# Moving the four chunk-state products of a scan tile into one block on TensorE

### What is the reference?

```python
decay_states = jnp.exp(A_cum[..., -1:] - A_cum)
states = jnp.einsum('bclhn,bhcl,bclhp->bchpn', Bcn, decay_states, Xc)   # a chunk's own state
chunk_decay = jnp.exp(A_cum[..., -1])
def step(carry, inp):
    st, dec = inp
    new = dec[..., None, None] * carry + st
    return (new, carry)
...
init = jnp.zeros((b, NH, P, N), xs.dtype)
_, prev_states = jax.lax.scan(step, init, (states_c, decay_c))
...
Y_off = jnp.einsum('bclhn,bchpn,bhcl->bclhp', Ccn, prev_states, state_decay)   # from carried states
Y = (Y_diag + Y_off).reshape(b, t, NH, P) + D[None, None, :, None] * Xh
```

### What was edited?

The four chunk-state products of a tile are issued in one block, in the order (b, j) = (0, 0), (0, 1), (1, 0), (1, 1), so that the banks `ring[0]` and `ring[1]` alternate; before, two of one j, both into one bank, followed each of the two carried products. The block stands behind the first carried product; the second carried product is now the last of the round. The block waits for both banks (`e2` and `e3` of tile n + 1) and for `x_dec`. The other instructions and their order stay.

```diff
--- before.py
+++ after.py
@@ -575,10 +575,8 @@
                 if CT - 1 in chunks:
                     last.then_inc(s["y_diag"], 1)
 
-            def states(n, q, j, ahead):
-
-                if ahead > 0:
-                    pe.wait_ge(s[f"e{2 + j}"], done(n + 1))
+            def carried(n, q, j):
+
                 if j == 0:
                     pe.wait_ge(s["y_scaled"], done(n, 1))
                     pe.wait_ge(s["state1"], done(n, 2))
@@ -588,11 +586,20 @@
                     last = nc.tensor.matmul(off[:, k, :, j, :], state[:, q, 128 * k:128 * k + 128],
                                             cx[:, q, j].rearrange("p a b -> p (a b)"), start=True, stop=True)
                 last.then_inc(s[f"y_off{j}"], 1)
+
+            def chunk_states(n, q, ahead):
+
+                pe.wait_ge(s["x_dec"], done(n))
+                if ahead > 0:
+                    pe.wait_ge(s["e2"], done(n + 1))
+                    pe.wait_ge(s["e3"], done(n + 1))
                 for b in range(2):
-                    ch, rows = 2 * b + j, slice(CH * (2 * b + j), CH * (2 * b + j) + CH)
-                    last = nc.tensor.matmul(ring[j][NS * b:NS * b + NS, :], bn[rows, q, :], xdec[rows, q, :],
-                                            start=True, stop=True)
-                last.then_inc(s[f"s{j}"], 1)
+                    for j in range(2):
+                        rows = slice(CH * (2 * b + j), CH * (2 * b + j) + CH)
+                        last = nc.tensor.matmul(ring[j][NS * b:NS * b + NS, :], bn[rows, q, :], xdec[rows, q, :],
+                                                start=True, stop=True)
+                        if b == 1:
+                            last.then_inc(s[f"s{j}"], 1)
 
             def project_out(n, q):
 
@@ -623,12 +630,13 @@
                 within_chunks(n, q, (2, 3))
                 if ahead > 0:
                     turn(n + 1, 1 - q)
-                states(n, q, 0, ahead)
+                carried(n, q, 0)
+                chunk_states(n, q, ahead)
                 if ahead > 0:
                     c_times_b(n + 1, 1 - q)
                 if ahead > 1:
                     project_xbc(n + 2, 0)
-                states(n, q, 1, ahead)
+                carried(n, q, 1)
 
             project_xbc(0, 0)
             decay_sums(0, 0, (0, 1), 0)
```

### What did one profiled run look like?

How to read it: one execution, slowest core, us unless ns; L and a number is a source line. 1 busy time by engine, 2 the same in 40 slices (tenths; PEclk the granted TensorE clock), 3 DMA queues, 4 the chain that set the end, 5 groups by cost and what they waited for, 6 DMA issues and landing times. The chain is left out here.

```text
span 1658.8 us, 43050 instructions
## 1 busy us (share of the span) xinstructions
PE 1403.1 (85%) x11690; PEld 1107.7 (67%) x11691; DVE 1088.4 (66%) x4493; ACT 783.0 (47%) x2158; POOL 501.7 (30%) x520
## 2 busy tenths in 40 slices
PE   4758999999999999946767760499999999999797
PEld 3636777777777777733444440488888888888686
DVE  2337888888888888746888872266666666666122
ACT  3536677677677677522323210145454545455011
POOL 6200000000000000013577776444444444444000
PEclk9978999999999999857978875699999999999899
DMA  4213343343343344311332332466566556664685
GB/s 148 85 35 99 125 139 107 116 147 106 108 141 121 108 133 130 105 52 54 101 115 100 109 109 91 150 175 186 180 180 186 176 176 182 180 182 146 230 304 191
DMA packets 126309, 228.32 MB, mean 138 GB/s; under 512 B 38194, under 2 KB 83892, under 8 KB 126132
## 3 DMA queue, kind: packets, MB, share of 16 engines
q1 hardware_dynamic: 69488, 132.92, 25.5%
q0 software_dynamic: 20352, 57.37, 9.4%
q10 hardware_dynamic: 36420, 37.44, 8.4%
HBM read 102.21 MB, written 125.44 MB: 137 GB/s over the span
## 5 line engine op out<-in xcount | busy, mean ns | idle before, releaser
L1564 POOL DMA_INDIRECT y_rows<-p_y,p_to x228 | 218.7, 959 | 263.7 <-ACT p_y L1723 137.0
L1614 PE MATMUL p_y<-p_w,p_hT 88*128 x912 | 234.9, 379 | 0.0
L744 POOL TENSOR_TENSOR small<-small,c_minus_half 128x1 f32<-128x1 f32 x32 | 30.4, 949 | 628.5 <-DVE small L857 628.5
L1358 POOL DMA_INDIRECT x_rows<-row,scatter_to x192 | 188.9, 984 | 99.9 <-issue 56.5
L1697 ACT ACTIVATE p_th<-p_h 128x176 f32<-128x176 f32 x230 | 73.1, 318 | 300.7 <-DVE p_picked L1651 184.6
L1596 PE MATMUL p_h<-p_w,p_xT 128*128 x920 | 191.2, 331 | 12.7 <-issue 4.9
L693 ACT ACTIVATE xbd<-xdt 32x128 f32<-32x128 f32 x512 | 157.1, 307 | 39.6 <-DVE xdt L804 34.1
L1667 DVE SCALAR_TENSOR_TENSOR p_h<-p_th,p_h 128x176 f32<-128x176 f32 x230 | 77.7, 338 | 146.5 <-ACT p_th L1697 145.0
L1596 PEld LDWEIGHTS p_h<-p_w,p_xT 128*128 128x128 f32 x920 | 138.7, 191 | 39.2 <-issue 32.5
L1614 PEld LDWEIGHTS p_y<-p_w,p_hT 88*128 88x128 f32 x912 | 154.9, 190 | 12.4
L758 DVE SCALAR_TENSOR_TENSOR acc<-xw,c_conv_w,acc 128x128 f32<-128x128 f32 x480 | 142.9, 348 | 26.7 <-ACT acc L660 22.2
(11 more groups left out here) (250 smaller groups left out, 2850.3 us busy)
## 6 DMA issues: line engine op xcount, KB each, us to landing
x_rows<-fill SPq DMA_DIRECT2D x128, 479.5 KB, 5.1
p_xe<-x_rows ACTq DMA_DIRECT2D x234, 137.0 KB
p_y<-y_rows SPq DMA_DIRECT2D x32, 768.0 KB, 5.1
p_w<-in_w SPq DMA_DIRECT2D x128, 176.0 KB
p_x<-in_x SPq DMA_DIRECT2D x16, 512.0 KB, 3.8
xin<-in_x SPq DMA_DIRECT2D x32, 128.0 KB, 2.1
out<-p_res ACTq DMA_DIRECT2D x8, 512.0 KB, 3.2
y_rows<-p_y,p_to POOLq DMA_INDIRECT x228
```

The costliest lines, as they stand in the source:

```text
L1358: nc.gpsimd.indirect_dma_start(tok["x_rows"], bass.IndirectOffsetOnAxis(ap=tok["scatter_to"][:, r, t, k:k + 1], axis=0), tok["row"][:, r, ...
L1564: pool.indirect_dma_start(y_rows, bass.IndirectOffsetOnAxis(ap=to[:, q], axis=0), ys[:, q], None)\
L1614: last = nc.tensor.matmul(ps_y[q % 2][:, 0:H], hT[:, q % 2, k * TILE:(k + 1) * TILE], w2[:, bass.ds(buffer, 1), k * H:(k + 1) * H].rearran ...
```

### How fast was the old version?

| | before |
|---|---|
| median of 3 runs | 1661.26 us (1658.83 to 1662.71) |
| profiled execution | 1660.69 us, span 1658.8 us, mean granted TensorE clock 0.925 |
| busy share of the span | PE 85%, PEld 67%, DVE 66%, ACT 47%, POOL 30% |
| 348 to 366 us, one round of the scan, 18.00 us | PE 17.87, PEld 13.77, DVE 15.67, ACT 12.72 us, granted clock 1.00 |

### What was predicted before the run?

TensorE, VectorE and ScalarE, nearly continuous in the scan's 32 tiles, bound it by handing over; state0, gated y and squares leave little to win. 0 to -0.1 us per tile, 0 to -3 us in all, gave 1660.5 us, range 1655 to 1685.

### What happened to the run time?

New time over old: 0.9970, so close to no change.

| | before | changed |
|---|---|---|
| median of 11 runs | 1660.55 us (1657.83 to 1662.71) | 1655.47 us (1652.37 to 1656.08) |
| ratio | | 0.9970, 95% interval 0.9961 to 0.9979 |
| profiled execution | 1660.69 us, span 1658.8 us | 1656.01 us, span 1654.0 us |
| PE busy share of the span | 85% | 83% |
| mean granted TensorE clock | 0.925 | 0.912 |

The kernel became 0.3% faster, 5.1 us by the medians and 4.8 us by the two spans.

What follows compares the result with a forecast made beforehand.

Steps and rivals of the forecast that it cites:

- the three chances: Whole kernel: faster by over 0.2% 0.2, within 0.2% 0.43, slower by over 0.2% 0.37.
- the sum: Scan, 32 tiles: 0 to -0.1 us per tile, 0 to -3 us in all.
- four products on four row strips overlap: Chunk-state products in the scan: four take about 1.0 to 1.1 us where two blocks took 2.0.
- most of the saved 1 us has no way out: Scan tile: some 1 us of TensorE work goes, at most 0.1 to 0.2 us to win before the output projection.
- The second carried product, forecast to stay where it was: Scan tile: starts at 351.18, just behind VectorE's state0 at 351.07; a block no longer than the old pair leaves that.
- The price: Column sums at 357.44 need ScalarE's squares, ending at 357.39, which do not move; 0 to -0.1 us per tile.
- The way to the other side: Chunk-state block overlaps only by twos, takes 2.0 us; VectorE's chain 1 us later, 32 tiles cost 26 to 28 us.

### Why was the prediction right in its mechanism and small in its size?

The main cause: the four chunk-state products of a tile, each on 32 rows of its own in TensorE's array, run in the time of two, and of the 1 us that this takes off TensorE per round, 0.10 us reaches the end. The rounds at full clock went from 18.00 to 17.90 us, 3.1 us over 30 of them, out of 5.1 us by the medians (1660.55 to 1655.47 us, ratio 0.9970, 0.9961 to 0.9979).

The forecast was 1660.5 us, range 1655 to 1685, and "faster by over 0.2%", which came out, had the smallest of the three chances, 0.2. The measured time lies only 0.5 us inside the lower bound, and it is 2 us beyond the 0 to 3 us that the sum allowed; those 2 us no step of the prediction explains (point 5).

1. Forecast: four products on four row strips overlap and take 1.0 to 1.1 us instead of two blocks of 1.0. It was so: 184 records of 613 ns filled 25.0 us instead of 49.4, 1.09 us a tile. All four start within 0.02 us, and the next block 1.02 us behind them. With the products issued in two pairs again, one behind the first carried product and one behind C times B, the kernel took 1680.17 us, and the round 18.69 us. Even a pair already ran in about the time of one product: a matmul record of the output projection, 256 columns wide, takes 0.23 us of TensorE (eight from 355.81 to 357.64 us), so two of 512 columns take an estimated 0.92 us, where a pair took 1.00 us to the next block's start. The Trainium skill, TensorE: Matmul & The Clock Gate, section "Why this matters for your kernels", says that products over few rows run at the same time once each lies in a row group of its own; the trace agrees (1.09 us for four). The Trainium skill, TensorEngine Tiling (Array Packing), section "Gotcha 1: PSUM Pressure", says that different row tiles cannot use one PSUM bank at once. The measurement differs and decides here: two products of different rows write into the two halves of one bank's partitions, and all four start within 0.02 us. Issued bank by bank, the block filled the same 25.0 us, and the round was 17.91 us.

2. Forecast: most of the saved 1 us has no way out, since VectorE's chain to the gated y and ScalarE's squares end just ahead of what waits for them. That held. (The second carried product, forecast to stay where it was, came 0.07 us earlier, and the gated y with it.) TensorE got the pair behind the second carried product off its hands, and met a new wait of 0.77 us for VectorE's state ahead of the decay products, in every round. Its busy time fell by 0.90 us a round, and the round by 0.10.

3. Forecast: 0 to 0.1 us per round, 0 to 3 us in all, with the likeliest case at 0.8 us. This is the term that was mis-sized: the rounds gave the top of it, 0.103 us, 3.1 us over 30. The price was read off the start of the weight load of the column sums (357.44 us, 0.05 us behind the squares' end at 357.39). But weights load while the matmul before them still streams. The first matmul of the sums started only at 357.64, behind the projection's last and 0.25 us behind the squares, and the eight weight loads, held up by it, took 1.06 us. Once the projection started 0.2 us earlier (0.13 in every other round), TensorE was ready ahead of the squares, and the weights showed a wait for them in the trace (0.23 us). The loads cannot begin before the squares end, so they began when they had before, but now ran through in 0.97 us. So the next block started only 0.1 us earlier: more than the 0.05 us between squares and weight load, and less than the 0.2 us by which the matmul moved. With a quarter of ScalarE's copies ahead of the squares left out, the kernel before kept its round of 18.00 us, and the changed one fell to 17.84: ScalarE was no limit before the change and held back 0.055 us of it after. I had priced that run at 0.14 us, again too much on one row.

4. The way to the other side: if the four had overlapped by twos alone, 26 to 28 us were to be lost against the kernel before, 1688 us, which lay outside the stated range. It was priced by half too high: issued as two pairs, the products cost 18 us (1680.17 against 1662.11 us). The weights of the second carried product came 0.78 us later (4.66 us behind ScalarE's copy of B in the same round, against 3.88), not 1 us, and the round grew by 0.69 us, not by 0.8 to 0.9.

5. The other 2 us of the 5.1 are not settled. In the two traces they hide behind larger differences of opposite sign, each with another granted clock. At the start of the scan the changed kernel was 2.9 us later, but ahead of its first chunk-state product, so this is not the change. Behind the 30 rounds it was 4.3 us shorter, 4.2 of it in the last round (19.70 and 15.46 us), which ran mostly at 1.2 GHz in the one and at 2.4 GHz in the other. In eight traces the skip product of that round (D times x, eight records) ran at 1.2 GHz four times and at 2.4 GHz four times, with either form of the chunk-state products, and the round took 18.8 to 19.7 us or 15.4 to 15.7. That the change moves the clock is not shown. At the lower level the two forms lay further apart, 0.5 to 0.9 us in that round against 0.1 to 0.3, which may be a part of the 2 us. Timed alone, the change in the loop's 28 rounds gave a ratio of 0.9973 (0.9961 to 0.9984), and that in the first and the last three 0.9987 (0.9971 to 1.0002); neither interval tells 0 from 2 us at the ends. A difference of this size also came without the change: the kernel before, with a quarter of ScalarE's copies left out and its rounds the same, was 3.4 us faster.

### What carries over to other kernels?

Where small products lie on different row strips of the array, issue all of them in one block: four took 1.09 us where a block of two took 1.07, and the order of the banks did not matter. Before counting the gain, look at every engine whose results the busiest one picks up later in the round. Here 1 us off TensorE met VectorE and ScalarE 0.1 us behind it. Do not read that slack off the start of a weight load alone, which comes while the matmul before still streams (0.2 us ahead of its own matmul here), nor off the matmul alone. Look at how long the whole group of loads takes: 1.06 us held up and 0.97 us running through gave the 0.1 us of this round.

### What did the runs show of the hardware?

The expensive surprise was the clock at the end of the scan. VectorE's chain leaves TensorE idle ahead of the last two output projections, 2.4 and 2.2 us before the change and 3.4 and 3.3 us after. The projection behind the idle time then takes 3.78 us instead of 1.99. That gap alone does not bring the clock down: with a quarter of ScalarE's copies left out of the kernel before, the carried products ahead of it already took 1.94 us instead of 1.07. TensorE comes back to 2.4 GHz sometimes ahead of the token sums and sometimes only at the carried products, one block after another at half speed:

```profile
697.71 3.78 PE L602 MATMUL bank_out<-c_w_out,y 128*128 128x256 f32 x8 [2.39 <-DVE y L852]
...
704.92 2.07 PE L566 MATMUL bank_diag<-cv,skip_diag 128*128 128x128 f32 x8
```

```profile
697.38 3.78 PE L609 MATMUL bank_out<-c_w_out,y 128*128 128x256 f32 x8 [3.39 <-DVE y L860]
...
703.07 1.16 PE L566 MATMUL bank_diag<-cv,skip_diag 128*128 128x128 f32 x8
```

The first fence is the timeline of the kernel before, the second that of the changed one; L566 is the skip product. That return alone moves one execution by 3 to 4 us, as much as the change. Over rounds at full clock the traces agree to 0.01 us a round (18.00 us three times and 17.90 or 17.91 three times), which the times of whole runs could not show.
